# Convolution of a MetaFormer layer: y's two halves in one 384-column product

**Profile.** One profiled execution on the slowest core, in us unless ns is written; L12 is line 12 of the kernel. 1 busy time (PEld: TensorE's weight loads), 2 busy tenths in 40 slices (PEclk: granted clock), 3 DMA queues, 4 the chain that ended last, 5 costly groups with the idle time before them and its releaser, 6 DMA issues.

```text
span 389.7 us, 7950 instructions; the slowest of 8 cores (386.4 to 389.7 us)
## 1 busy us (share of the span) xinstructions
PE 371.4 (95%) x3078; PEld 267.8 (69%) x3078; DVE 333.1 (85%) x581; ACT 228.6 (59%) x321; POOL 212.0 (54%) x169
## 2 busy tenths in 40 slices
PE   8999897999999999999999999999999999889995
PEld 6666554556648846855874884686488457879995
DVE  2789999989898898989989889997989996986832
ACT  3699997576618536742761863575185569765500
POOL 3003317883915912950790492099959996797100
PEclk9999999899999999999999999999999999999999
DMA  8960103005311161081144106013230494000102
GB/s 202 325 206 21 54 2 108 2 4 159 108 56 56 64 209 53 3 209 62 56 117 154 56 22 181 13 42 98 65 110 2 113 311 135 3 3 2 63 22 82
DMA packets 11068, 34.57 MB, mean 89 GB/s; under 512 B 1086, under 2 KB 3774, under 8 KB 10518
## 3 DMA queue, kind: packets, MB, share of 16 engines
q1 hardware_dynamic: 11030, 34.05, 28.9%
HBM read 32.28 MB, written 1.57 MB: 87 GB/s over the span
## 4 chain that ended last, share of the span: by engine, by line
PE 55%; DVE 17%; issue 6%; ACT 2%; POOL 1%; DVEq 0%; ACTq 0%; POOLq 0%
PE bank L1698 24%; PE bank L1736 17%; PE bank L1915 8%; DVE main_arena L830 4%; PE bank L1725 3%; DVE main_arena L826 2%; DVE ch_max L885 2%; PE bank L1658 1%; DVE main_arena L658 1%; DVE yx_arena L765 1%; DVE main_arena L775 1%; DVE main_arena L656 1%; DVE mx L939 1%; POOL main_arena L485 1%; ACT main_arena L1369 1%
## 5 line engine op out<-in xcount | busy, mean ns | idle before, releaser
L1698 PE MATMUL bank<-vt_arena,main_arena 128*128 128x512 f16 x588 | 132.1, 379 | 0.0
L474 POOL TENSOR_TENSOR main_arena<-main_arena 128x512 f16<-128x512 f32 x53 | 68.7, 1319 | 96.5 <-ACT main_arena L1333 79.2
L1736 PE MATMUL bank<-yx_arena,main_arena 128*128 128x192 f16 x1152 | 99.8, 246 | 2.7 <-DVE main_arena L830 1.3
L1736 PEld LDWEIGHTS bank<-yx_arena,main_arena 128*128 128x128 f16 x1152 | 95.4, 98 | 5.6 <-DVE main_arena L830 2.4
L1698 PEld LDWEIGHTS bank<-vt_arena,main_arena 128*128 128x128 f16 x588 | 56.7, 98 | 62.0
L830 DVE TENSOR_TENSOR main_arena<-main_arena 128x1024 f16<-128x1024 f32 x47 | 69.6, 1483 | 3.6 <-ACT main_arena L1369 3.6
L826 DVE SCALAR_TENSOR_TENSOR main_arena<-ch_arena,ch_scale,bank 128x1024 f32<-128x1024 f32 x46 | 57.4, 1278 | 13.2 <-PE bank L1725 11.5
L1369 ACT ACTIVATE main_arena<-main_arena 128x1024 f16<-128x1024 f32 x48 | 50.4, 1053 | 26.4 <-DVE main_arena L826 25.4
L1317 ACT ACTIVATE main_arena<-main_arena 128x1024 f32<-128x1024 f32 x15 | 15.7, 1049 | 42.1 <-DVE main_arena L775 42.0
L1333 ACT ACTIVATE main_arena<-main_arena 128x512 f16<-128x512 f32 x51 | 29.5, 619 | 14.1 <-POOL main_arena L488 12.8
L1915 PE MATMUL bank<-vt_arena 128*128 128x192 f16 x384 | 33.3, 246 | 1.6 <-DVE vt_arena L354 1.3
(11 more groups left out here) (296 smaller groups left out, 562.9 us busy)
## 6 DMA issues: line engine op xcount, KB each, us to landing
ch_arena<-in_cheb SPq DMA_DIRECT2D x23, 512.0 KB, 4.9
main_arena<-in_vst SPq DMA_DIRECT2D x4, 1024.0 KB, 16.0
main_arena<-in_bs SPq DMA_DIRECT2D x8, 512.0 KB, 4.0
ch_arena<-in_wt SPq DMA_DIRECT2D x8, 512.0 KB, 4.8
main_arena<-in_wt SPq DMA_DIRECT2D x4, 1024.0 KB, 10.2
out<-ch_arena SPq DMA_DIRECT2D x8, 192.0 KB, 2.5
x<-in_x SPq DMA_DIRECT2D x2, 384.0 KB, 5.3
x<-in_x SPq DMA_DIRECT2D x1, 768.0 KB, 8.2
```

The lines of the kernel that those rows point to most:

```text
L474: nc.gpsimd.tensor_tensor(sig[q % 2][:, SIG_AT[f], 1], src, sig[q % 2][:, SIG_AT[f], 0], ALU.subtract).then_inc(s["lo"], 1)
L1698: last = nc.tensor.matmul(p_l[:, b], sig[q % 2][:, SIG_AT[f], w, t * P:(t + 1) * P], vt[:, v, x, t], start=(start and t == 0 and w == 0 an ...
L1736: last = nc.tensor.matmul(p_d[:, i, 0:C], pkx[:, w, k, t], yx[:, i, t, m, k * C:(k + 1) * C], start=(t == 0 and k == 0 and w == 0 and m == 0),
```

**Starting point.**

| | before |
|---|---|
| median of 3 runs | 392.24 us (390.77 to 392.64) |
| profiled execution | 391.47 us |
| its span on the slowest core | 389.7 us (cores 386.4 to 389.7) |
| TensorE, PE | 371.4 us busy, 95% |
| VectorE, DVE | 333.1 us, 85% |
| ScalarE, ACT | 228.6 us, 59% |
| GpSimd, POOL | 212.0 us, 54% |
| convolution matmuls | 99.8 us, 1152 of 192 columns |
| chain that ended last | PE 55%, DVE 17% |

**Computes.**

```python
# x: (16, 1024, 12, 16); K = 3; cheb: (3, 1024, 1024)
# the convolution's input is x normalized over its 1024 nodes
E = softmax(Ve @ sigmoid(prod_t + be))               # temporal attention, 12 x 12
x_tat = einsum('bnft,btu->bnfu', xp, E)
S = softmax(Vs @ sigmoid(prod_s + bs), axis=1)       # spatial attention, 1024 x 1024 for each batch
rhs_c = einsum('kij,bij,bift->kbjft', cheb, S, x_tat)
out = relu(einsum('kbjft,kfo->bjot', rhs_c, Theta))
x = x + out
t = tokens(x); t = t + base(ln(t)) + lora_of_top_2_experts(ln(t))
```

**Change tried.** For units 0 to 13 the product of the high half of the masked softmax with y's high half and the one with y's low half become one matmul of 384 columns: its left 192 columns hold high x high, its right 192 columns high x low. The low x high product goes on into the left columns. ScalarE then scales the right columns into `conv` (`cross`), VectorE scales the left columns and adds `conv` (`both`), and ScalarE applies the relu in place. Units 14 and 15 stay as they were. The sum of the chebyshev maxima, `p_chs`, moves to a free column of its bank. In the first stage VectorE's `row_max` and `y_low(8)` change places with a `v_combine`.

```diff
-        p_chs = bank[:, 6, C:C + 1]
+        p_chs = bank[:, 6, 2 * C:2 * C + 1]
...
+                def both(n, i):
+
+                    dve.wait_ge(s["cross"], n + 1)
+                    nc.vector.scalar_tensor_tensor(conv[:, :], p_d[:, i, 0:C], oscale[:, i:i + 1], conv[:, :], ALU.mult, ALU.add).then_inc(s["both"], 1)
...
                 ch_max(0, 2)
-                v_combine(1, 1, B12, B11, ALU.subtract, False)
-                y_low(8)
                 dve.wait_ge(s["mm"], 2)
                 row_max(0, BA, 0)
+                y_low(8)
+                v_combine(1, 1, B12, B11, ALU.subtract, False)
...
                     mask(n - 1, 0)
+                    both(n - 2, 0)
                     mask(n - 1, 1)
...
                     low(n, 0)
+                    both(n - 1, 1)
                     if q == LAST - 1:
                         w_top()
                     mask(n, 2)
...
-                def relu(n, i):
+                def cross(n, i):
+
                     act.wait_ge(s["conv"], 3 * n + 3)
                     act.wait_ge(s["osc"], n + 1)
+                    wait(act, s["x2"], n)
+                    nc.scalar.activation(conv[:, :], p_d[:, i, C:2 * C], ACT.Copy, scale=oscale[:, i:i + 1]).then_inc(s["cross"], 1)
+
+                def relu(n, i):
                     if n < UNITS - BL:
-                        wait(act, s["x2"], n)
-                    nc.scalar.activation(conv[:, :] if n < UNITS - BL else p_d[:, i, 0:C], p_d[:, i, 0:C], ACT.Relu, scale=oscale[:, i:i + 1]).then_inc(s["relu"], 1)
+                        act.wait_ge(s["both"], n + 1)
+                        nc.scalar.activation(conv[:, :], conv[:, :], ACT.Relu).then_inc(s["relu"], 1)
+                        return
...
+                    cross(n - 2, 0)
+                    high(n - 1, 0)
                     relu(n - 2, 0)
-                    high(n - 1, 0)
                     first_product(q)
...
-                    relu(n - 1, 1)
+                    cross(n - 1, 1)
                     if not last:
                         factor(q + 1, A_S2, z[:, 0, 0])
+                    relu(n - 1, 1)
                     high(n, 2)
...
+                            if n < UNITS - BL:
+
+                                nc.tensor.matmul(p_d[:, i, 0:2 * C], pkx[:, 0, k, t], yx[:, i, t, :, k * C:(k + 1) * C],
+                                                 start=(t == 0 and k == 0), stop=False, skip_group_check=True)
+                                last = nc.tensor.matmul(p_d[:, i, 0:C], pkx[:, 1, k, t], yx[:, i, t, 0, k * C:(k + 1) * C],
+                                                        start=False, stop=(t == NT - 1 and k == K - 1), skip_group_check=True)
+                                continue
                             for w, m in ((0, 0), (0, 1), (1, 0)):
                                 last = nc.tensor.matmul(p_d[:, i, 0:C], pkx[:, w, k, t], yx[:, i, t, m, k * C:(k + 1) * C],
```

More of the change, by code:

```diff
@@ L307, in metaformer_program @@
                  "xn xth xtl klf klh kll kf kf1 kh klx lr lrh lrl y yh yl vsqa vsqv vsum vsc vh vh1 vl vls vs vc bs "
-                 "prod z tanh sig comb hi lo mm t1 u cmax c nmax exp rden osc tr2 pk pkh pkl conv relu x2 chmax chsum chs "
+                 "prod z tanh sig comb hi lo mm t1 u cmax c nmax exp rden osc tr2 pk pkh pkl conv cross both relu x2 chmax chsum chs "
                  "wmax wam wtr wtop wall fc ws wh wl gu gh upl hx0 stat ref sd kmean kshift xk u7 dk s7 sq7 mean mean0 zc0v zc0p zc1 dev var newt rsb zs zh zl_p zl_v gate top dif tix ex2 hw hwtr hwt xb o oev out").split()
@@ L1377, in exp @@
                                          scale=fac[:, 1:2], accum_out=den[:, i:i + 1]).then_inc(s["exp"], 1)
-                def relu(n, i):
+                def cross(n, i):
                     act.wait_ge(s["conv"], 3 * n + 3)
                     act.wait_ge(s["osc"], n + 1)
+                    wait(act, s["x2"], n)
+                    nc.scalar.activation(conv[:, :], p_d[:, i, C:2 * C], ACT.Copy, scale=oscale[:, i:i + 1]).then_inc(s["cross"], 1)
+                def relu(n, i):
                     if n < UNITS - BL:
-                        wait(act, s["x2"], n)
-                    nc.scalar.activation(conv[:, :] if n < UNITS - BL else p_d[:, i, 0:C], p_d[:, i, 0:C], ACT.Relu, scale=oscale[:, i:i + 1]).then_inc(s["relu"], 1)
+                        act.wait_ge(s["both"], n + 1)
+                        nc.scalar.activation(conv[:, :], conv[:, :], ACT.Relu).then_inc(s["relu"], 1)
+                        return
+                    act.wait_ge(s["conv"], 3 * n + 3)
+                    act.wait_ge(s["osc"], n + 1)
+                    nc.scalar.activation(p_d[:, i, 0:C], p_d[:, i, 0:C], ACT.Relu, scale=oscale[:, i:i + 1]).then_inc(s["relu"], 1)
                 def w_high(i):
```

**Predicted.** TensorE was taken to set the main loop's time, VectorE close behind. The terms -1.1 + 1.7 + 0.5 + 1.2 gave +2.3 us; with a little off for unseen slack the forecast was 394.0 us, range 391.0 to 397.0.

**Effect.** The kernel now needs 1.0% more time.

The changed kernel takes 395.40 us (median; 394.87 to 395.60) against 392.12 us for the kernel before timed beside it: 1.0100 times as long, with a 95% interval of 1.0076 to 1.0123. The profiled execution took 395.52 us, its slowest core 393.7 us.

A forecast was written before the change was run, and what follows sets the result against it.

The forecast's parts named there:

- the last iteration at 1.2 us: Last iteration: the new pass ends near 330.3, mask 2 used to start at 329.08; unit 14's convolution waits, +1.2 us.
- The loop at +1.1 us net: Main loop: TensorE saves 1.1 us, loses 1.7 us behind late additions and 0.5 us behind late masks.
- TensorE's 1.1 us saved: Main loop: one product of 384 columns and one of 192 replace three of 192, 3.3 ns less a pair, -1.1 us.
- 1.7 lost behind a late addition: First half of six loop iterations: VectorE's added pass, with 0.05 us of slack, delays TensorE 0.28 us each, +1.7 us.
- 0.5 behind a late mask: Second half of loop iterations: mask 2 moves back about 0.85 us, eating the convolution's slack, perhaps 0.1 us each, +0.5 us.
- The first stage, taken for a chance of gain: First stage, rival: TensorE's 2.80 us wait goes and VectorE's additions hide, 389 us; chance of faster 0.13.

**Why the prediction was wrong.**

The direction was right, slower. The forecast of 394.0 us against 392.24 put 1.8 us on the kernel, a ratio of 1.0045; 3.3 us came between the medians, and a ratio of 1.0100. The sum was built from the wrong places, and that it came out no further off is luck: 1.1 us that it gave to the main loop did not come there, and stood in for losses that it did not have.

**The main cause.** The main loss lies in the last iteration, and it comes from the units 11 to 13. With the old order of the first stage, putting these three units back into the old form took 395.23 us to 390.64, level with the 391.25 of the kernel before (ratio 0.9988, 0.9956 to 1.0021). At unit 11 VectorE waits for ScalarE's pass over the finished sum; behind it stand a 3 x 3 scaling, a mask and 6 us of scale factors for the next layer, and VectorE finishes those well after TensorE has passed on. The mask behind the scaling started 1.37 us later than before, counted from unit 12's transposes, and 0.74 us of that is the scaling itself: pushed back, it met a GpSimd pass and took 1.24 us instead of 0.50. In the loop a late VectorE catches up at its next wait for TensorE; here it has none before the maxima of cheb, and TensorE waited for these 2.29 us instead of 0.78. With unit 11 alone back in the old form the scaling took 0.50 us again, the wait was 1.35 us and the time 393.05.

**The step that failed first: the last iteration at 1.2 us.** For this term the prediction saw only unit 13's pass and the mask that it makes late, at the end of that iteration. In the traces, with the first stage in its old order, the median core's position moved from 0.32 us ahead of the kernel before at unit 13 to 2.57 us behind it at the end, 2.9 us. About 0.8 us of that, from unit 14 on, is what the prediction priced at 1.2. The rest is in the first half of the iteration, which it did not look at: it followed mask 2 of unit 12 only as far as the convolution that it feeds, and not the scale factors behind it. Behind the longer wait the granted clock also fell, on four of the eight cores, to 0.50 for some 3.4 us (on core 0 from 320.40 to 323.75 us), the lower of the two levels (1.2 GHz). From unit 13's transposes to unit 14's these cores took 22.1 to 23.0 us, the others 21.5, and a core before 19.7. But the clock is not what was lost: from unit 13's transposes to the end of the span these four took 91.87 to 91.95 us, the other four 91.71 to 91.84, and the median core before 89.2. With the three units in the old form no core lost clock there. Why some cores lose it and some with the same wait don't stays open.

**The loop at +1.1 us net.** That was TensorE's 1.1 us saved, 1.7 lost behind a late addition (0.28 in each of six iterations: VectorE's pass less a slack of 0.05 us; the pass, read as 0.35 us, went into that sum as 0.33 and measured 0.41) and 0.5 behind a late mask. Measured on the median core from unit 1 to unit 13: -0.25 us. TensorE's saving was near: an undisturbed iteration fell from 32.87 to 32.76 us (core 4), 0.11 where 0.16 was forecast, and a pair now starts every 245 ns (14 pairs in 3.43 us), for the 247.5 of three matmuls before (24 in 5.94 us). The losses didn't come, though their first links did: the mask of the second half was 0.84 us late, 0.85 forecast. The delay moved the next subtraction off GpSimd's pass, and the subtraction took 1.42 us instead of 2.23. In the first half likewise a subtraction took 1.22 us instead of 1.40, and the addition with 0.05 us of slack came no later: it started 15.45 us after the first product of the iteration, 15.43 before. A new stall of TensorE behind a late addition appears on every core in the first iteration alone, 0.50 us on core 4 at 116.71 us; there the median core loses 0.76 us. It gets this back later, for the most part where every core before had a stall after all: at about 280 us, outside the stretch that the prediction looked at, TensorE's wait fell from about 0.75 us to 0.33.

**The first stage, taken for a chance of gain.** The sum put the new order of VectorE's instructions there at nothing; as a rival the prediction held that it might remove TensorE's 2.80 us wait on the slowest core. The new order makes such waiting the rule: alone it took 393.64 us against 391.25, a ratio of 1.0053 (1.0018 to 1.0088), and the first transposes started 2.29 us later on the median core. The two combinations of Vs, now back to back, each wait for a running GpSimd subtraction to end, 4.87 us instead of 2.97; with GpSimd held back until they were done they took 2.47, though the transposes still started at 87.6 to 88.0 us, as GpSimd was then late itself. The wait on the slowest core was the bad one of two alignments, and six other cores had the good one. The Trainium skill, "SBUF — State Buffer", section "Who interferes with whom", says that VectorE and GpSimd share a port pair as an exclusive lock and that the order of issue, not the shape, decides who blocks. The trace agrees: 1.21 us or 3.03 us for the same instruction, and one GpSimd pass of 3.1 where its others took 2.1.

The order's 2 us are clear in the cores' spans. Over all runs the median core took 387.7 us before, 390.4 with the new order alone, 390.4 with the rest of the change in the old order, and 392.5 with both. In the measured time, which is the slowest core's, the two losses do not add: 393.64 us with the order alone and 395.23 with the rest alone, against 391.25; 395.40 with both, against 392.12. In the old order a core can be later than any in the new: in the run with unit 11 alone in the old form one core had a granted clock of 0.50 in the first stage from 68.45 to 75.25 us and reached the first transposes at 90.39 us, the other seven at 85.4 to 86.4, while in the changed kernel all eight lay between 87.9 and 89.5. So how much of the 3.3 us the order carries on the slowest core is not settled; the rest of the change makes as much without it.

**What to carry to other kernels.**

A wait put into an engine's program costs what the work behind it has no slack for: follow it past the next consumer to the place where that engine next waits by itself, and look above all at iterations that differ from the rest. Before an idle time is read as a gain to be had, compare the cores: where it stands on some cores only, as the 2.80 us here on two of eight, it can be an alignment of two engines that the next order of instructions makes the rule. Passes over SBUF on VectorE and GpSimd are to be priced as alone or blocked, not by their mean.

**What the runs showed of the hardware.**

A VectorE scaling of 3 x 3 elements took 1.24 us where it met a GpSimd pass (292.05 to 293.32 us), and it ended as that pass did; in the kernel before it took 0.50 us and also ended with a GpSimd pass, at 291.7 us. So the size of an instruction does not bound the time for which it is blocked, and 0.7 us of delay came from a 3 x 3 tile. The Trainium skill's "SBUF — State Buffer", section "SBUF: two separate sides", has the loser block for the whole instruction, and the two rows fit that.
